# Attention scores issued two steps at a time, and the output weights split later

### What is the reference?

```python
q2 = (q @ wiq.T + biq).reshape(N, H, D).transpose(1, 0, 2)
k2 = (k @ wik.T + bik).reshape(N, H, D).transpose(1, 0, 2)
v2 = (v @ wiv.T + biv).reshape(N, H, D).transpose(1, 0, 2)
scores = jnp.einsum('hnd,hmd->hnm', q2, k2) * scale + mask[None]
attn = jax.nn.softmax(scores, axis=-1)
out = jnp.einsum('hnm,hmd->hnd', attn, v2)
out = out.transpose(1, 0, 2).reshape(N, OUT_F)
return out @ wo.T + bo
```

### What was edited?

The scores of steps g+2 and g+3 are issued together at every even step g, ahead of the transposes; before, each step issued one block, behind its transposes. VectorE makes the logits two steps ahead instead of one. ScalarE splits WO's first four units at steps 20, 22, 24, 25 instead of 9, 12, 15, 18, with VectorE one step behind it, and the products of these units stand at steps 23, 24, 26, 27 instead of 23 to 26.

```diff
-WO_STEPS = (9, 12, 15, 18)
+WO_STEPS = (20, 22, 24, 25)
+WO_FIRST = {23: 0, 24: 1, 26: 2, 27: 3}
+SCORES_AT = {g: ((g + 2, g + 3), ())[g % 2] for g in range(4, 24)}
...
+            logits(TURN + 2)
             for g in range(TURN + 1, PAIRED + TAKE):
                 if g - 1 in WO_STEPS:
                     next_lo(U_WO + WO_STEPS.index(g - 1))
                 if g >= TAKE and (g - TAKE) % NT == 0:
                     take_o_lo((g - TAKE) // NT)
-                if EARLY <= g + 1 < PAIRED:
-                    logits(g + 1)
+                if EARLY <= g + 2 < PAIRED:
+                    logits(g + 2)
                 if g - TURN < PAIRED:
                     take_pt_lo(g - TURN)
                 if EARLY <= g < PAIRED:
...
-            first_wo = PAIRED - 1
             for g in range(TURN, PAIRED + WEIGH):
-                k = g - first_wo
-                if 0 <= k < 4:
+                k = WO_FIRST.get(g)
+                if k is not None:
                     pe.wait_ge(logit_made, 2 * PAIRED)
                     pe.wait_ge(o_ready, k + 1)
                     pe.wait_ge(lo_split, U_WO + k + 1)
                     n_tile(k * UNIT, o_hi, o_lo, k * N, 0, k == 0, False)
+                for n in SCORES_AT.get(g, ()):
+                    if n < PAIRED:
+                        scores(n)
                 if g - TURN < PAIRED:
                     turn_p(g - TURN)
-                if EARLY <= g + 2 < PAIRED:
-                    scores(g + 2)
-                if 0 <= k < 4:
+                if k is not None:
                     n_tile(k * UNIT, o_hi, o_lo, k * N, 1, k == 0, False)
                 if g >= WEIGH:
                     weigh_v(g - WEIGH)
```

### Where does the old version spend its time?

One profiled execution on the slowest core, in us unless ns is written; L12 is line 12 of the kernel. 1 busy time (PEld: TensorE's weight loads), 2 busy tenths in 40 slices (PEclk: granted clock), 3 DMA queues, 4 the chain that ended last, 5 costly groups with the idle time before them and its releaser, 6 DMA issues.

```text
span 756.7 us, 10592 instructions
## 1 busy us (share of the span) xinstructions
PE 744.8 (98%) x3757; PEld 647.1 (86%) x3757; DVE 379.7 (50%) x800; ACT 296.3 (39%) x465; POOL 404.9 (54%) x267
## 2 busy tenths in 40 slices
PE   9999999999999999999999999999999999999994
PEld 7999999998777788888888888888888888888883
DVE  5699995446469937651241423232232414232975
ACT  6463334344469833643232232332332332324312
POOL 4147788884677844354544544544544444445941
PEclk9999999999999999999999999999999999999998
DMA  8974445446310255833232232232222232324302
GB/s 322 397 307 139 139 124 155 111 140 185 73 1 1 62 163 142 358 141 112 84 112 109 85 111 100 94 111 96 99 111 86 108 111 85 110 83 167 112 28 84
DMA packets 34327, 97.58 MB, mean 129 GB/s; under 512 B 12086, under 2 KB 12087, under 8 KB 33782
## 3 DMA queue, kind: packets, MB, share of 16 engines
q1 hardware_dynamic: 24336, 92.42, 33.4%
q0 software_dynamic: 9616, 4.61, 4.4%
q10 hardware_dynamic: 342, 0.13, 0.1%
HBM read 89.59 MB, written 7.55 MB: 128 GB/s over the span
## 4 chain that ended last, share of the span: by engine, by line
PE 97%; ACT 1%; DVE 1%; issue 1%; POOLq 0%; ACTq 0%; POOL 0%; DVEq 0%
PE bank L1213 27%; PE bank L1214 27%; PE bank L1215 27%; PE bank L1489 5%; PE bank L1486 4%; PE bank L1317 2%; PE bank L1331 2%; PE bank L1283 1%; PE bank L1231 1%; PE bank L1238 1%; PE bank L1450 1%; PE bank L1423 0%; PE bank L1549 0%; ACT prob L702 0%; ACT pt_hi L711 0%
## 5 line engine op out<-in xcount | busy, mean ns | idle before, releaser
L480 POOL TENSOR_TENSOR w_lo<-raw,w_hi 128x1024 fp32r<-128x1024 f32 x86 | 213.6, 2487 | 214.3 <-ACT w_hi L627 181.6
L627 ACT ACTIVATE w_hi<-raw 128x1024 fp32r<-128x1024 f32 x104 | 110.0, 1058 | 204.8 <-PE bank L1215 196.3
L1215 PE MATMUL bank<-w_hi,mean_lo 128*128 128x512 f32 x378 | 148.3, 392 | 0.0
L1214 PE MATMUL bank<-w_lo,mean_hi 128*128 128x512 f32 x378 | 148.2, 392 | 0.0
L1213 PE MATMUL bank<-w_hi,mean_hi 128*128 128x512 f32 x378 | 147.0, 389 | 0.0
L1153 DVE TENSOR_TENSOR bank<-bank,rcount 128x384 f32<-128x384 f32 x64 | 36.2, 566 | 198.7 <-PE bank L1489 198.4
L533 POOL DMA_INDIRECT count_table<-found,place_at x51 | 86.2, 1691 | 46.1 <-DMA count_table<-found,place_at 38.1
L1215 PEld LDWEIGHTS bank<-w_hi,mean_lo 128*128 128x128 f32 x378 | 70.9, 188 | 14.9
L1214 PEld LDWEIGHTS bank<-w_lo,mean_hi 128*128 128x128 f32 x378 | 70.9, 188 | 13.7
L1213 PEld LDWEIGHTS bank<-w_hi,mean_hi 128*128 128x128 f32 x378 | 71.0, 188 | 13.4
L871 DVE TENSOR_TENSOR w_lo<-raw,w_hi 128x1024 fp32r<-128x1024 f32 x56 | 68.4, 1221 | 22.4 <-ACT w_hi L627 10.6
(11 more groups left out here) (219 smaller groups left out, 1403.6 us busy)
## 6 DMA issues: line engine op xcount, KB each, us to landing
raw<-weights SPq DMA_DIRECT2D x144, 512.0 KB, 3.2
count_table<-nothing SPq DMA_DIRECT2D x8, 576.0 KB, 10.1
a_hi<-count_table SPq DMA_DIRECT2D x1, 4608.0 KB, 14.5
keys_b<-key_row POOLq DMA_DIRECT2D x1, 1728.0 KB, 14.6
xt_raw<-x_t SPq DMA_DIRECT2D x4, 384.0 KB, 7.5
keys_a<-key_row POOLq DMA_DIRECT2D x1, 1536.0 KB, 8.4
x<-x_nat SPq DMA_DIRECT2D x1, 1536.0 KB, 6.4
out_dram<-result SPq DMA_DIRECT2D x6, 256.0 KB, 2.0
```

Of the source, the lines that this page charges most:

```text
L480: g.tensor_tensor(w_lo[:, s], raw[:, s], w_hi[:, s], ALU.subtract).then_inc(lo_split, 1)
L627: a.activation(w_hi[:, s], raw[:, s], ACT.Copy).then_inc(hi_split, 1)
L1214: mm(dst, l_hi, r_lo, start=False, stop=False)
L1215: return mm(dst, l_lo, r_hi, start=False, stop=stop)
```

### How long did it take before?

| what | value |
|---|---|
| time, median of 3 runs | 758.94 us (758.82 to 758.99) |
| the profiled execution: its time, its span | 758.39 us, 756.7 us |
| PE busy over the span | 744.8 us (98%) |
| DVE, ACT, POOL busy over the span | 379.7, 296.3, 404.9 us |
| ScalarE's split of a unit (L598), mean | 1059 ns |
| VectorE's split of a unit (L871), mean | 1221 ns |
| score matmuls (L1317) in the chain that ended last | 2% of the span |
| transposes of probabilities (L1331) in that chain | 2% of the span |

### What was predicted before the run?

TensorE was taken to bound the attention stage, with VectorE and ScalarE close behind. 758.9 - 3.4 (nine score-block edges) + 1.4 (new waits) = 756.9 us, range 755.0 to 758.9.

### Did it help?

The edit hardly moved the run time (+0.47%).

The changed kernel took 762.35 us (median of 6 runs, 762.08 to 762.61) against 758.93 us before, a ratio of 1.0047 with a 95% interval of 1.0037 to 1.0057: slower by 3.4 us, where 2 us less were forecast.

What follows compares the result with a forecast made beforehand.

Steps and rivals of the forecast that it cites:

- the edges of score blocks: Attention stage, TensorE: half-height score matmuls meet full-height ones; 0.38 us per edge, nine edges go, 3.4 us saved.
- new waits: Attention stage, TensorE: 1.4 us given back, from waits at every third step, the first value product and step 22.
- six waits for probabilities: Transposes at every third step, waiting for probabilities through ScalarE, VectorE and GpSimd: each wait grows by 0.1 us.
- the start and to step 22: First value product, behind two score blocks, and transposes of step 22, with no scores ahead: 0.8 us more wait together.
- the moved WO splits: Splits of 1.06 us on ScalarE, 1.22 us on VectorE: should be done before steps 23 to 27 want them.
- The slack of ScalarE and VectorE in mid-stage: Mid-stage, VectorE busy 9.61 and ScalarE 9.51 of 10 us: four WO splits leave, giving both slack.
- The other side: Bursts starve, then crowd ScalarE: third-step waits +0.5 us, start and end 1 us each; 760.5 us; slower by over 0.2%: 0.09.

### Why was the prediction wrong?

The forecast of 756.9 us set 3.4 us saved at the edges of score blocks against 1.4 us of new waits; 762.35 us were measured.

**The gain was sized rightly.** The forecast took 0.38 us off for each of nine pairs, 3.4 us in all, for edges between half-height and full-height matmuls. The same two steps, without waits, take 4.80 us after the change and 5.18 us before, so a pair saves 0.38 us and nine save 3.4 us. The Trainium skill, "TensorEngine Tiling (Array Packing)", Key Properties, says that a change of the tiling mode drains the engine; the trace agrees for blocks of 64 rows among matmuls of 128: from the last pair of score matmuls to the transposes it shows 0.27 us (216.09 to 216.36), from one score block to the next 0.18 us (215.55 to 215.73), as within a block.

**The waits were mis-sized, and the largest was put in the wrong place.** The forecast let six waits for probabilities grow by 0.1 us each and gave 0.8 us to the start and to step 22, 1.4 us together. Measured against unhindered steps, the waits sum to 7.9 us, of which 1.1 us stood there before: 6.8 us more, not 1.4. The forecast looked for them where they had shown before, at the transposes of every third step. The largest came where none had shown: at the first value product of a new pair of heads, which must wait until ScalarE and VectorE have taken the last pair's output from the one bank that holds it. TensorE loses 1.49 us before it at step 11, 1.48 us at step 17, 1.28 us at step 20 and 0.3 us each at steps 8 and 14. The start of the stage, which with step 22 was given 0.8 us, lost 1.7 us, and step 22 1.36 us.

**The main cause** is therefore this: the score blocks that the change moves were what hid the handoff. Before, a block of 0.73 us stood between the transposes and the value products of every step. With the pairs, an odd step has no block at all, and from the transposes of step 10 to the value products of step 11 TensorE has 2.32 us of work of its own, while the chain through ScalarE and VectorE that must be done in that time takes 3.81 us: two copies, two exponentials, the output's copy, its low part. Three runs show it for steps 11 and 17, each by another link. With a block put back behind the transposes of steps 10, 11, 16 and 17 the kernel took 760.90 us, 1.98 us over the kernel before in place of 3.42, and steps 7 to 19 took 31.53 us, less than the 31.96 us of before. With VectorE's part taken out of the handoff, in a kernel that leaves the rounding rest of the attention output out, it took 761.31 us, and the wait at step 11 fell from 1.25 to 0.58 us. With all nine pairs kept and the output's copy moved ahead of the exponentials on ScalarE it took 760.89 us.

**The last steps have another cause.** From the value products of step 19 to the first WO product the kernel took 10.31 us in place of 8.21, which is 2.10 of the 3.47 us that the stage grew by. Neither score blocks put back singly at steps 20 and 21 (10.30 us) nor the output's copy moved ahead (10.24 us) shortened it. The forecast put the moved WO splits at nothing as long as they are done in time for their products; two of them, 1.06 us each, now stand on ScalarE in this stretch and make it busy for 9.85 of 10.31 us. With the splits back at their old steps, and the pairs kept, the stretch took 9.38 us; with the splits moved and no pairs, 9.22 us. So each half of the change costs about 1 us there. That ScalarE's load sets the pace in it fits these numbers, but no run shows it alone.

**The slack of ScalarE and VectorE in mid-stage was real and did not help.** The forecast counted on the departure of four WO splits from mid-stage, where these engines were busy 9.5 and 9.6 us of 10. They fell to 8.6 and 8.5 us, and TensorE waited all the same, because ScalarE came to the copy only behind two exponentials: with the copy ahead of them, and the same work, the wait at step 11 fell from 1.25 to 0.67 us. The move of the splits alone did no good in the old schedule (760.48 us; 0.37 us longer in the stage), and with the pairs it gained 0.6 us (762.94 us with the old WO schedule, 762.35 us with the new). The forecast that the splits would be done in time for the products held; that the split of step 20 stands ahead of the output's copy on ScalarE was overlooked, and with the old WO schedule the wait between the transposes and the value products of that step went from 1.28 to 0.2 us, while others grew in mid-stage.

**The other side** was named at 760.5 us, with larger waits for the probabilities at each third step and 1 us lost at the start and at the end each: ScalarE starved and then crowded by the bursts. The start and the end lost more than that, and the waits in between were for the output's handoff; the price was nearly 2 us higher.

**What stays open.** By parts of the stage, the 3.47 us are 0.63 us at the start, 0.74 us in steps 7 to 19 and 2.10 us from step 19 on. The three runs take away the middle part and a little more. The start is back at 8.30 us, less than the 8.71 us of before, when it has single blocks again, in the run that also puts them back at steps 10, 11, 16, 17, 20 and 21; that kernel's stage is longer than before by 1.24 us, and its last part alone by 2.09 (it took 761.53 us, with 1.5 us lost behind the stage). No run mended the start and the last part together, so that such a kernel would gain is not shown.

### What carries over to other kernels?

A block of work that looks like an interruption on the fullest engine may be the cover of somebody else's latency. Before such blocks are grouped, list each handoff that crosses to other engines and back, with the work that lies between its two ends in every step, odd and even, and compare that with the length of the chain, queue order included. A bank that the next group needs, and whose copy stands in an in-order program behind work that is not urgent, is the first place to look.

### What did the runs show of the hardware?

Two blocks of half-height matmuls in a row leave no gap between them: TensorE's weight loads after the change run on through both blocks, and sit idle 0.35 us ahead of the first and 0.26 us behind the last (columns as in the timelines above, PEld is the weight load):

```profile
215.10 0.19 PEld L1320 LDWEIGHTS bank<-t_hi 64*128 64x128 f32 x2 [0.35 <-issue]
...
215.56 0.19 PEld L1320 LDWEIGHTS bank<-t_hi 64*128 64x128 f32 x2
...
216.36 0.31 PEld L1334 LDWEIGHTS bank<-ident,prob 128*128 128x128 f32 x3 [0.26 <-issue]
```

A change of the columns shows no such gap: where the value products go from 128 columns to 64, the next matmul starts 0.17 us after the one ahead of it (239.21 to 239.38), as among themselves.

Not expected either: GpSimd's scatters of counts, one every 3.2 us at best and each behind the transfer of the one ahead of it, end just when the norm behind them is due. In the kernel before the last one starts at 297.72 us, and the variance that the norm needs is there at 299.1 us. In two of the runs the last one started at 302.20 and 302.94 us, and TensorE waited 1.5 and 2.7 us for the norm; in the second the scatters stood up to 7.1 us apart. Why they came later there is not shown. Behind the 2.7 us without work TensorE's granted clock fell from 1.00 to 0.50, and cost another 1.6 us; behind the 1.5 us it stayed at 1.00.
